# Expert blocks: one PSUM bank for three row transposes, weight splits in halves, a new order on four engines

**Trace summary.** The page is one execution under the profiler, slowest core; times in us unless marked ns, Lnnn a source line. Parts: engine busy times, 40 slices in busy tenths (PEclk is TensorE's granted clock), DMA queues, the critical chain, the costliest instruction groups (busy, mean ns, idle before and its releaser), DMA issues. The chain is left out here.

```text
span 3766.9 us, 102354 instructions
## 1 busy us (share of the span) xinstructions
PE 3272.9 (87%) x37447; PEld 2558.9 (68%) x37447; DVE 1999.6 (53%) x3904; ACT 1483.8 (39%) x2968; POOL 1085.9 (29%) x859
## 2 busy tenths in 40 slices
PE   8579999999999956999972598888889888898896
PEld 6457777777777745777772477676667667676675
DVE  5135454544544455455451266666656656666575
ACT  3244544544445423333310244343433343343342
POOL 1012222222222211111124433333334333343332
PEclk9789999999999977999965799999999999999998
DMA  4541121221211145122133443343333433444331
GB/s 156 216 145 59 53 61 58 59 60 51 67 57 54 56 166 231 68 82 82 40 107 130 168 134 125 124 153 117 127 118 127 132 131 125 130 129 138 135 113 44
DMA packets 263323, 407.75 MB, mean 108 GB/s; under 512 B 85859, under 2 KB 151524, under 8 KB 248422
## 3 DMA queue, kind: packets, MB, share of 16 engines
q1 hardware_dynamic: 226982, 288.95, 23.9%
q10 hardware_dynamic: 18752, 63.25, 4.4%
q0 software_dynamic: 17280, 51.41, 3.8%
HBM read 288.48 MB, written 121.32 MB: 109 GB/s over the span
## 5 line engine op out<-in xcount | busy, mean ns | idle before, releaser
L1861 PE MATMUL e_bank_k<-e_xt,e_w 128*128 128x512 f32 x1824 | 519.2, 425 | 41.5 <-issue 35.8
L1861 PEld LDWEIGHTS e_bank_k<-e_xt,e_w 128*128 128x128 f32 x1824 | 339.4, 198 | 124.2 <-issue 56.8
L627 PE MATMUL c_bank_k<-c_cth,c_wk 128*128 128x512 f32 x1536 | 415.1, 412 | 0.8 <-DVE c_vend L920 0.8
L627 PE MATMUL c_bank_k<-c_wv,c_cth 128*128 128x512 f32 x1536 | 414.2, 411 | 0.0
L1791 POOL TENSOR_TENSOR e_w<-e_w,e_w 128x2048 fp32r<-128x2048 f32 x74 | 338.2, 4571 | 57.7 <-ACT e_w L2090 57.7
L788 ACT ACTIVATE c_probs<-c_bank_s,c_negmax 128x257 f32<-128x257 f32 x512 | 236.8, 473 | 288.3 <-DVE c_negmax L874 240.4
L1806 POOL DMA_INDIRECT out<-e_y,e_put x76 | 77.9, 1025 | 898.1 <-DVE e_y L2334 886.4
L868 DVE COPY c_v<-c_bank_k 128x512 f32<-128x512 f32 x256 | 177.0, 692 | 292.6 <-PE c_bank_k L627 290.7
L627 PEld LDWEIGHTS c_bank_k<-c_cth,c_wk 128*128 128x128 f32 x1536 | 271.2, 190 | 82.0 <-issue 26.4
L627 PEld LDWEIGHTS c_bank_k<-c_wv,c_cth 128*128 128x128 f32 x1536 | 269.3, 188 | 81.2 <-issue 26.0
L2140 ACT ACTIVATE e_ex<-e_ex 128x512 f32<-128x512 f32 x304 | 190.0, 630 | 317.0 <-DVE e_ex L2286 317.0
(11 more groups left out here) (246 smaller groups left out, 5739.0 us busy)
## 6 DMA issues: line engine op xcount, KB each, us to landing
e_w<-w SPq DMA_DIRECT2D x74, 1024.0 KB, 5.2
e_vw<-values_scratch SPq DMA_DIRECT2D x152, 256.0 KB, 2.8
c_ct<-ctx_t SPq DMA_DIRECT2D x128, 256.0 KB
rows_scratch<-c_pad ACTq DMA_DIRECT2D x4, 5168.0 KB, 20.5
e_xr<-rows_scratch SPq DMA_DIRECT2D x19, 1024.0 KB, 8.0
values_scratch<-e_vs SPq DMA_DIRECT2D x76, 256.0 KB, 3.0
xn_scratch<-n_xt ACTq DMA_DIRECT2D x16, 1024.0 KB, 5.8
a_xn<-xn_scratch ACTq DMA_DIRECT2D x16, 1024.0 KB
```

What stands on the lines that cost most here:

```text
L627: last = nc.tensor.matmul(bank_k[k][:], lhs, rhs, start=(c == 0 and q == 0), stop=(c == CC - 1 and q == 2))
L1861: last = nc.tensor.matmul(bank_k[bank][:], lhs, rhs, start=(c == 0 and q == 0), stop=(c == C - 1 and q == 2))
```

**Timings so far.**

| quantity | value |
|---|---|
| profiled execution, its time | 3768.62 us |
| its span | 3766.9 us |
| mean granted TensorE clock | 0.926 |
| PE busy over the span | 3272.9 us (87%) |
| DVE / ACT / POOL busy | 1999.6 / 1483.8 / 1085.9 us |
| L1791 low half of a weight (POOL) | 74 of 4571 ns |
| L2090 high half, two of four chunks (ACT) | 148 of 1049 ns |
| L1861 products (PE), the largest group | 1824 of 425 ns |
| stage 2200 to 2300 us: PE busy, clock | 92.05 us, 0.97 |
| stage 3400 to 3500 us: PE busy, clock | 84.22 us, 0.91 |
| L2291 four sums of a slot (DVE, 2836.12 us) | 2.46 us |

**Reference program.**

```python
for e in range(e_total):
    # order: member tokens of expert e first
    q = (xg @ wq[e] + bq[e]).reshape(b, s, h, hd)    # 128 x 32 tokens, 16 heads of 32
    k = (xg @ wk[e] + bk[e]).reshape(b, s, h, hd)
    v = (xg @ wv[e] + bv[e]).reshape(b, s, h, hd)
    att = jnp.einsum('bqhd,bkhd->bhqk', q, k) * sm_scale
    att = jax.nn.softmax(jnp.where(validg[:, None, None, :], att, -1e9), axis=-1)
    y = jnp.einsum('bhqk,bkhd->bqhd', att, v).reshape(b, s, d)
    out = out.at[bidx, order].add(wg[..., None] * (y @ wo[e] + bo[e]))
```

**Change tried.** Rows 0 to 2 of the next input go through `bank_t` and row 3 through `bank_o` (before: alternating); the last slot has a new order on PE and DVE. Weight halves are split, counted and awaited one by one, after the third copy of a slot. ScalarE copies transposes 0, 1 and 2 and DVE only 3 (before: 0, 2 and 1, 3). DVE evicts the codes before and between the sums of exponentials. The sync engine issues value store 1 before the next query weight, and value store 2 before a value load.

```diff
@@ store and load order (sync)
                 if not last:
                     if not near:
-                        load_w(e2, QQ, split_of(s, KQ))
                         ...
                         load_bias_qk(e2)
                     store_v(s, n, 1)
+                    if not near:
+                        load_w(e2, QQ, split_of(s, KQ))
+                    store_v(s, n, 2)
                     load_v(n, 0)
-                    store_v(s, n, 2)
                     store_v(s, n, 3)
@@ low halves of weights (gpsimd)
-                wait(pool, s_seen, (s_w_hi, q))
-                nc.gpsimd.tensor_tensor(w[m][1][:], src, w[m][0][:].bitcast(F32), ALU.subtract).then_inc(s_w_split, 1)
+                for k in range(2):
+                    wait(pool, s_seen, (s_w_hi, 2 * q - 1 + k))
+                    c = slice(2 * k, 2 * k + 2)
+                    nc.gpsimd.tensor_tensor(w[m][1][:, c], src[:, c], w[m][0][:, c].bitcast(F32),
+                                            ALU.subtract).then_inc(s_w_split, 1)
@@ products (tensor): each half waits for its own weight half
                 if what == "k" and g == 0:
-                    need(pe, s_t_free, at_t(s - 1, T_X[part]) + 1)
-                    need(pe, s_o_free, at_o(s - 1, O_X[part]) + 1)
-                if part == 0 and g == 0 and what in "qv":
-                    need(pe, s_w_split, split_of(s, QQ if what == "q" else VQ))
...
+                    need(pe, s_t_free, at_t(s - 1, T_X[1 + part]) + 1)
+                    if part == 1:
+                        need(pe, s_o_free, at_o(s - 1, O_X) + 1)
+                    need(pe, s_w_split, 2 * split_of(s - 1, KQ) - 1 + part)
+                if g == 0 and what in "qv":
+                    need(pe, s_w_split, 2 * split_of(s, QQ if what == "q" else VQ) - 1 + part)
@@ last slot (tensor)
                     half(3)
+                    if j == SUP - 1:
+                        inputs = not last and not near
+                        half(4)
+                        half(5)
+                        if inputs:
+                            turn_rows(at_t(s, T_X[0]), n + 1, 0)
+                        sums(s, j)
+                        if inputs:
+                            turn_rows(at_t(s, T_X[1]), n + 1, 1)
+                        half(6)
+                        turn_sums(s, j)
+                        if inputs:
+                            turn_rows(at_t(s, T_X[2]), n + 1, 2)
+                        half(7)
+                        if inputs:
+                            turn_rows(at_o(s, O_X), n + 1, 3)
+                        return
@@ slot (scalar): next_weight(k) is high half k of the slot's weight
                     turned(s, j, 0)
                     ...
-                    if j == 0 and not last:
-                        next_w(s, QQ, use(s - 1, ("q", 3)))
                     ...
-                    take(0)
+                    if j == 0 and not last:
+                        take(0)
+                        turned(s, j, 1)
+                    else:
+                        turned(s, j, 1)
+                        take(0)
                     turned(s, j, 2)
+                    next_weight(0)
                     take(1)
+                    next_weight(1)
                     if not (last and j == SUP - 1):
                         exps(m + 1)
                     take(2)
@@ slot (vector)
-                    turned(s, j, 1)
-                    turned(s, j, 3)
+                    turned(s, j, HG - 1)
+                    if meta:
+                        settings(n, 1 - b, next_half)
+                        edges(n, 1 - b)
                     for r in range(HG):
                         if more:
                             shift(m + 1, r)
-                        if r == 1:
+                        if r == 1 and j < SUP - 1:
                             normalise(s, j)
...
+                    if j == SUP - 1:
+                        if inputs:
+                            rows_lo(n + 1, 0)
+                        normalise(s, j)
+                        if inputs:
+                            rows_lo(n + 1, 1)
+                        output(s, j, b)
+                        if inputs:
+                            rows_lo(n + 1, 2)
+                            rows_lo(n + 1, 3)
+                        finish()
                     else:
...
+                        output(s, j, b)
+                        if meta:
+                            codes_last(n, 1 - b, at_t(s, T_META))
+                    for r in range(HG):
+                        if more:
+                            total_of(m + 1, r)
+                        if meta and r == 1:
+                            codes_main(n, 1 - b, at_o(s, O_META))
+                    if j < SUP - 1:
+                        finish()
```

More of the change, by code:

```diff
@@ L1520, in moe_phase @@
     SUMS = (0, 2, 4, 7)
-    T_META, T_X = 12, (17, 18)
-    O_META, O_X = 6, (9, 10)
+    T_META, T_X = 12, (17, 18, 19)
+    O_META, O_X = 6, 9
     def at_t(s, k):
-        gone = (3 if k > T_META else 2) if isinstance(s, int) and s == LAST else 0
-        return 5 + 19 * s + k - gone
+        gone = (4 if k > T_META else 3) if isinstance(s, int) and s == LAST else 0
+        return 7 + 20 * s + k - gone
     def at_o(s, k):
-        gone = (3 if k > O_META else 2) if isinstance(s, int) and s == LAST else 0
-        return 5 + 11 * s + k - gone
+        gone = (2 if k > O_META else 1) if isinstance(s, int) and s == LAST else 0
+        return 3 + 10 * s + k - gone
     def split_of(s, m):
@@ L1654, in load_w @@
             def load_w(e, m, q):
-                need(sp, s_w_split, q)
+                need(sp, s_w_split, 2 * q)
                 sp.dma_start(w32[:], w_d[e, m]).then_inc(s_w_in, 16)
@@ L1715, in _ @@
             load_w(e1, KQ, 1)
-            sp.wait_ge(s_o, 2)
-            sp.wait_ge(s_t, 2)
+            sp.wait_ge(s_t, 3)
+            sp.wait_ge(s_o, 1)
             load_rows(1)
@@ L1879, in output @@
                     need(pe, s_o_split, s * SUP + j)
-                    if j == 1:
-                        need(pe, s_w_split, split_of(s, OQ))
+                if j == 1:
+                    need(pe, s_w_split, 2 * split_of(s, OQ) - 1 + part)
                 product(bank, u, part, lambda c, a, d: (oth[a][:, c, :], w[OQ][d][:, c, :]))
@@ L1887, in chunk @@
                 if what == "k" and g == 0:
-                    need(pe, s_t_free, at_t(s - 1, T_X[part]) + 1)
-                    need(pe, s_o_free, at_o(s - 1, O_X[part]) + 1)
-                if part == 0 and g == 0 and what in "qv":
-                    need(pe, s_w_split, split_of(s, QQ if what == "q" else VQ))
-                if part == 0 and g == 0 and what == "k":
-                    need(pe, s_w_split, split_of(s - 1, KQ))
+                    need(pe, s_t_free, at_t(s - 1, T_X[1 + part]) + 1)
[4 more added lines that the diff above has]
+                    need(pe, s_w_split, 2 * split_of(s, QQ if what == "q" else VQ) - 1 + part)
                 if what in "kq":
@@ L1899, in chunk, with turn_rows @@
                     output(s, g, part)
-            def turn_rows(u_t, u_o, n, c):
+            def turn_rows(u, n, c):
                 if c == 0:
                     need(pe, s_xr_in, 16 * n + 16)
-                bank, s_done, s_free, u = (bank_t, s_t, s_t_free, u_t) if c % 2 == 0 else (bank_o, s_o, s_o_free, u_o)
+                bank, s_done, s_free = (bank_t, s_t, s_t_free) if c < 3 else (bank_o, s_o, s_o_free)
                 need(pe, s_free, u)
@@ L1990, in _ @@
             for c in range(C):
-                turn_rows(c // 2, c // 2, 0, c)
-            turn_codes_last(2, 0)
-            turn_codes(2, 0)
+                turn_rows(c if c < 3 else 0, 0, c)
+            turn_codes_last(3, 0)
+            turn_codes(1, 0)
             for n, (what, g) in enumerate(FIRST):
[L1995 to L1999, removed]
-                for part in range(2):
+                for part in range(2):
+                    if g == 0:
+                        pe.wait_ge(s_w_split, 2 * "kqv".index(what) + 1 + part)
+                    if n == 0:
+                        pe.wait_ge(s_t_free, 2 + part)
+                        if part == 1:
+                            pe.wait_ge(s_o_free, 1)
                     if what == "v":
@@ L2005, in _ @@
             for c in range(C):
-                turn_rows(3 + c // 2, 3 + c // 2, 1, c)
+                turn_rows(4 + c if c < 3 else 2, 1, c)
             pe.wait_ge(s_kt0, C)
@@ L2062, in slot @@
                     half(5)
-                    if j == SUP - 1 and not last and not near:
-                        turn_rows(at_t(s, T_X[0]), None, n + 1, 0)
                     turn_sums(s, j)
@@ L2070, in slot @@
                         turn_codes(at_o(s, O_META), n)
-                    if j == SUP - 1 and not last and not near:
-                        turn_rows(None, at_o(s, O_X[0]), n + 1, 1)
                     half(7)
```

(87 more changed lines are left out.)

**Forecast.** TensorE was taken to set the pace in the expert blocks. About 91 us of waits saved, perhaps 10 us from fewer slow products, about 2 us prologue cost, less a fifth: 3773 - 80 = 3693 us, range 3645 to 3742.

**Effect.** The kernel needs nearly the same time, 0.45% less.

The changed kernel takes 3758.28 us, the median of 7 runs (3745.76 to 3760.88), against 3773.14 us before. The ratio is 0.9955 with a 95% interval of 0.9939 to 0.9972: faster by 0.45%, where 80 us (2.1%) were forecast. The profiled execution took 3757.51 us, its span is 3755.8 us and the mean granted clock 0.928.

The account below looks back on a forecast made before the run.

Parts of the forecast that it names:

- The four waits it counted: TensorE's waits in the expert blocks, 44.0, 37.4, 37.0 and 21.5 us over some 18 supertiles; about 91 us together to be saved.
- 10 us from the clock: Six products after such a wait take 2.90 us against 1.65; fewer waits might return 10 us of that.
- less a fifth: A fifth taken off the forecast gain for waits that move elsewhere, giving 3773 - 80 = 3693 us.
- mask codes: TensorE's wait for codes DVE evicts only after the sums; codes ahead of 2.46 us of sums, all 37.0 us gone.
- DVE's second copy: TensorE's wait for DVE's copy, late after the residual; copy 1 on ScalarE removes about 15 of 21.5 us.
- ScalarE's third copy: TensorE's wait for a copy held behind a weight split awaiting its load; about 26 of 44.0 us saved.
- second weight halves: Half 1 waits for the next eviction, then ScalarE and GpSimd; 1 us of wait left per supertile.
- The row transposes: Transposes waiting for DVE's low half, behind a value eviction held by a store; 13 of 37.4 us saved, 1.3 left per supertile.
- the rival: Value weight, queued behind a 1 MB row load, lands later; v0 waits 6 us more per supertile (108 us), near 3790 us; slower 0.09.

**Why the prediction was wrong.**

**The four waits it counted.** The forecast was 3693 us: about 91 us saved on four kinds of TensorE's waits, 10 us from the clock, less a fifth. Measured were 3758.28 us. Three of the four waits went about as forecast: for the mask codes 37.0 us to none, for DVE's second copy 21.5 us to none, for ScalarE's third copy 44.0 to 6.4 us with 14.4 us of new waits for the second weight halves (18 us left were forecast, 20.8 measured).

**The step that failed: what stands behind the second weight half.** The prediction followed the second half, which waits for the next eviction, only to the product that reads the weight. It did not follow GpSimd's own order. Behind the split of the output weight stand the two row gathers that feed DVE's bias and residual. In the supertile read, GpSimd finished the first half and idled 1.55 us until ScalarE had written the second. Over 16 steady supertiles (2200 to 3600 us) the gather was issued 1.9 us later in the slot than before (median) and landed 3.9 us later. It had gone out ahead of two 1 MB loads in all 16, and after the change it went out behind the first of them in 13. The first gather took a median of 6.2 us to land before the change, 8.3 us after it, and 3.6 us when it was moved between the weight halves, well ahead of both loads; before the change alone it took 3.5 us where the first load followed 1.57 us later and 8.1 us where it followed 0.17 us later. The Trainium skill says in "DMA: Bandwidth & Descriptors", section "Issuing engines are not separate DMA queues", that transfers started by different engines run on the same 16 DMA engines and interleave; the trace agrees with these landing times. DVE, which had waited 2.6 us in all for gathered rows, now waited 65.2 us, and released a product bank late; TensorE waited 2.2 to 3.8 us for it in slot 2 of 16 steady supertiles. This is the main cause: with the gathers alone moved between the halves the kernel took 3677.86 us, 80 us less than the change and inside the forecast range, and delaying the gathers alone in the kernel before made that one 35 us slower. The moved gathers go out 2.2 us earlier than they did before the change, so the 80 us are what the place of the gathers was worth, not exactly what the delay cost. Of the 3.9 us, 1.9 are the later issue and the rest is the slower landing; what each costs in time was not tested by itself.

**The second cause: the rest of DVE's chain.** The prediction took the codes' earlier place as pure gain. But the wait for the codes had stood ahead of other steps of the same chain. In the kernel before, too, DVE came to the residual of slot 2 only after sums and codes; TensorE had by then waited for the codes, and did not wait for the residual. DVE's sums and residual, then TensorE's wait, in the kernel before:

```profile
2897.54 2.46 DVE L2291 TENSOR_REDUCE e_total<-e_ex 128x4 f32<-128x512 f32 x4
...
2905.45 0.75 DVE L2334 SCALAR_TENSOR_TENSOR e_y<-e_bank_k,e_wt,e_x 128x512 f32<-128x512 f32 x1 [0.26 <-DVE e_x L2324]
```

```profile
2902.41 0.63 PE L1964 MATMUL e_bank_t<-e_ident,e_ex 128*128 128x128 f32 x4 [2.15 <-DVEq L2261]
```

After the change TensorE waited for the residual in slot 3, mostly 0.6 to 1.1 us and 14.7 us in all, and 17.7 us for normalising and the output eviction, which now came behind the settings (a median of 2.62 us for their first operation, against 0.18 us before): some 32 us in place of the 37.0 us counted as gone. Moving the settings behind the output eviction and the residual ahead of the sums, where it had not stood before, gave 3711.14 us with the gathers left late and 3641.01 us with the gathers moved too. With the settings alone moved and the gathers early it was 3671.39 us, against 3677.86 us with the settings left ahead, so the residual's place is what counts. What its move gave is the gain of a new order and not only a loss of the change undone.

**The row transposes.** Forecast were 13 of 37.4 us saved; the wait was 43.0 us after, and 29.8 against 30.9 us in the steady part. The chain of shift, exponential, eviction, high and low half was priced at 1.3 us left per supertile; it left mostly 1.8 to 2.2 us, as much as the chain before it. That part of the change moved the wait and gained nothing that the trace shows; it was not undone by itself.

**The allowance and the rival.** A fifth of the gain was taken off for waits that move, without naming one; 59.9 us for the residual alone was about two thirds of the 91 us. The way to a slower kernel that the prediction named, the value weight landing 6 us later in each supertile, did not come: ScalarE's waits for weight loads fell from 53.3 to 24.6 us in the steady part, and TensorE's for a split was at most 0.9 us.

**The clock's share.** The 10 us expected from fewer slow products did not come: TensorE was busy for 3272.9 us before and 3277.4 us after, for the same 37447 matmuls. Such time came only with the long wait gone. The first lines of three profiles, for the change, the change with the gathers moved, and that with DVE's other order too:

```profile
PE 3277.4 (87%) x37447; PEld 2568.4 (68%) x37447; DVE 2013.8 (54%) x3828; ACT 1526.8 (41%) x3044; POOL 1099.8 (29%) x935
```

```profile
PE 3249.9 (88%) x37447; PEld 2552.9 (69%) x37447; DVE 1995.8 (54%) x3828; ACT 1528.3 (42%) x3044; POOL 1101.4 (30%) x935
```

```profile
PE 3238.5 (89%) x37447; PEld 2549.2 (70%) x37447; DVE 1952.5 (54%) x3828; ACT 1524.5 (42%) x3044; POOL 1101.6 (30%) x935
```

The profiled spans are 3755.8, 3681.1 and 3641.7 us. So moving the gathers took 74.7 us off the span: 47.2 us of TensorE's idle time, and 27.5 us in which the same matmuls kept it busy. From 2200 to 3500 us the granted clock rose from 0.96 to 0.98.

**What to carry to other kernels.**

When an operation is cut in two so that one part can wait for something later, read on in the queue of the engine that runs it: whatever stands behind the second part waits too, and a gather or load there hurts most. Put such issues into the gap between the parts. When a wait for one step of an engine's chain is taken out, list the other steps of that chain that release a buffer and price the wait for each; here some 32 of 37.0 us came back that way.

**What the runs showed of the hardware.**

**A tiny DVE operation held by GpSimd.** DVE's settings begin with a product of 128x16 numbers, which takes 0.18 us (median) in the kernel before. After the change it runs beside GpSimd's split of a weight and takes 2.16 to 3.97 us, median 2.62. DVE and GpSimd after the change:

```profile
2455.92 3.97 DVE L2265 TENSOR_TENSOR e_wt<-e_mt,e_tb 128x16 f32<-128x16 f32 x1
...
2460.12 2.29 DVE L2272 TENSOR_SCALAR e_edge<-e_tb,e_gain,e_base 128x2 f32<-128x2 f32 x1
```

```profile
2457.47 2.38 POOL L1794 TENSOR_TENSOR e_w<-e_w,e_w 128x1024 fp32r<-128x1024 f32 x1
2460.01 2.38 POOL L1794 TENSOR_TENSOR e_w<-e_w,e_w 128x1024 fp32r<-128x1024 f32 x1 [0.17 <-ACT e_w L2105]
```

Each DVE operation ends within 0.05 us of GpSimd's (2459.89 and 2459.85 us, 2462.41 and 2462.39 us). All 17 such products from 2200 to 3600 us end 0.04 us after a half of a weight split. The Trainium skill describes it in "SBUF — State Buffer", section "SBUF: two separate sides": GpSimd operations and DVE operations that run in a two-port mode or have two SBUF inputs share one port pair, which one of them holds for its whole instruction while the other blocks. The trace agrees with these ends, and shows the first DVE operation held through more than one GpSimd operation, back to back (the one before `L1794` began at 2456.22 us). It cost less than it looks: with the gathers early, moving the settings out of the way took the kernel from 3677.86 to 3671.39 us, which is inside the intervals.

**Waits cost more than their length.** Six products after a wait of 3.81 us took 2.90 us, and 1.65 us in steady work. The granted clock (third number from the end) was 0.50 in these 2.90 us, the lower of its two levels (1.2 and 2.4 GHz), and 1.00 in ten microseconds without idle time before:

```profile
2885.80:2888.70 2.90, 2.90 (x7) 2.21 (x8) 0.00 (x0) 0.00 (x0) 1.83 (x2) 0.50 0.23 81
2870.00:2880.00 10.00, 10.00 (x100) 8.45 (x97) 7.46 (x13) 5.40 (x9) 4.49 (x4) 1.00 0.66 185
```

Not every wait was followed by this. After the 16 waits of 2.2 to 3.8 us for the residual, the next six products took 2.90 us in seven cases, 2.0 to 2.6 us in four and about 1.64 us in five; after the 17 waits of up to 1.1 us they took at most 1.67 us. With the long waits gone, 47.2 us less idle time came with 74.7 us less span.
